# Routed experts in a two-layer transformer kernel: the first two pairs of expert weights loaded and split ahead of the flag, split weights in four places

## The chip, the cores and the metric

The kernel runs on one core of one Trainium2 chip. The metric is the device time of one execution in microseconds. TensorE multiplies matrices, ScalarE, VectorE and GpSimd work element by element, and SyncE starts transfers. Each engine takes its instructions in the order in which they are written and waits at semaphores for the others.

## The reference, cut to what matters

The input is 32 batches of 256 tokens with 128 features. Each batch passes attention, a mixture of experts, linear attention and a feed-forward network, each followed by a sum with its input and a layer norm:

```python
x = _layernorm(x + _L0_attn_ref(x, Q, K, VO))          # 16 heads
x = _layernorm(x + _L0_ffn_ref(x, router_w, w_gate, w_up, w_down, ws_gate_up, ws_down))
x = _layernorm(x + _L1_attn_ref(x, Wqkv, Wout, bout))  # linear attention
x = _layernorm(x + _L1_ffn_ref(x, w1_w, w1_s, w2_w, w2_s, h1_w, h1_s, h2_w, h2_s, w3_w, w3_s))
```

The change is in the mixture of experts: 64 experts, the 8 best of each token, and a capacity of 64 tokens for each expert over the whole input, counted in the order of the tokens. A token beyond it gets nothing from that expert:

```python
pos = jnp.cumsum(onehot, axis=0)[jnp.arange(N), flat_e] - 1
valid = pos < C                                         # C = 64
g = jnp.einsum('ecd,edf->ecf', xb, w_gate); u = jnp.einsum('ecd,edf->ecf', xb, w_up)
y = jnp.einsum('ecf,efd->ecd', silu(g) * u, w_down)     # F = 96
```

So after the first batches all experts are full, and only the shared expert (`ws_gate_up`, `ws_down`) is left.

## The kernel before, in words

The 32 batches run through a software pipeline written out by hand for each engine. One iteration handles four batches at once: `a` in attention, `b` in the end of attention, the experts and linear attention, and `c` and `d` in the two parts of the feed-forward network. `pipeline` (L73) writes the first three iterations out, puts the middle ones into a loop and writes the last four out. Within an iteration each engine has a list of steps, `at(b, routed)` and the like, and their order in that list is the order on that engine. Nothing reorders them.

Accuracy comes from splitting each float32 operand into a rounded high part and a remainder. ScalarE writes the high part (a Copy into `fp32r`), GpSimd or VectorE subtracts it from the original for the low part, and TensorE does three matmuls (`three`, L520) in place of one.

VectorE counts how many tokens each expert has taken (`places`, `liveness`) and writes `flag` (L1455): one while any expert has room. It also writes the experts' coefficients (L1457) and signals `coef_sb`. Each engine then reads `flag` into a register in its own step `routed` (on SyncE `experts_in`, L326) and branches. In the branch with experts the 64 experts are done as 32 pairs, in a loop of eight turns of four pairs `l` = 0 to 3:

- SyncE loads each pair's gate and up weights (192 KB) into one of four places of `wgu_in` (L334), signalling `rw_ld[l]`, once the low part of the pair four earlier is done (`rlo_sb`).
- ScalarE rounds it (`high`, L1023) into one of two places of `wguh`, `l % 2`, signalling `rhi_sb`. After each `tanh` of a pair it rounds the pair two ahead.
- GpSimd subtracts (`low`, L411, called at L420) into one of two places of `wgul`, signalling `rlo_sb`.
- TensorE multiplies (`gate_up`, L642), transposes the hidden values of two pairs (`turn_hidden`, L652) and multiplies by the down weights (`down`, L664).
- VectorE makes the hidden values out of tanh and products (L1362, L1370).

The two places of `wguh` and `wgul` lie in the tiles `a1h` and `a1l`, which the feed-forward network uses at other times of the iteration; `a2h` and `a2l` are its next pair of tiles. In the other branch each engine only raises the semaphores that the branch with experts would have raised.

Ahead of the first `gate_up` TensorE waits for four things of batch `b + 1` (L637 to L640), among them the exponentials of its fifth pair of heads (`ex_sb`, 10).

The steps around `routed` that the prediction speaks of: on ScalarE `ffn_copy` (L1172), `y_high` 5 (L998), the exponentials of pairs 3 and 4, `x3_high` (L1131, L1132), `routed`, `y_high` 6; on GpSimd `a3_low`, `routed`, `inverse_std` 3 (L405, L407), `centre`, `scale`, `x3_low`; on VectorE `ffn_sum` (L1529), `y_low` 5 (L1301), `x3_ready` (a normalization, L1344), the row maxima of pair 5 (L1307), `routed`, `moe_sum` (L1467), `y_low` 6. TensorE's `guard` (L560) of a pair needs that pair's `y_low`.

## Time and profile before

| | before |
|---|---|
| median of 3 runs | 2210.74 us |
| lowest, highest | 2207.14, 2212.94 us |
| the profiled execution's own time | 2211.96 us |
| its span, first to last instruction | 2210.2 us |
| mean granted TensorE clock | 0.982 |
| TensorE busy (matmuls) | 2123.5 us, 96% |
| VectorE busy | 1476.9 us, 67% |
| ScalarE busy | 1432.2 us, 65% |
| GpSimd busy | 714.3 us, 32% |

The busy times are sums over the whole span. The chain of work that ended last runs over TensorE for 87% of the span. The weights of the routed experts are loaded 128 times (32 pairs in each of 4 iterations), so 4 of the 32 iterations take the branch with experts, between about 95 and 555 us, and 28 don't. The profile's times are of that one execution.

### The profile page before, as it was taken

To read this page: it belongs to the slowest core of one execution; us is meant where nothing else is said; L and a number is where in the kernel's file an instruction comes from. 1 tells how busy PE (TensorE), PEld (TensorE's weight loads), DVE (VectorE), ACT (ScalarE), POOL (GpSimd) and SP (SyncE) were. 2 spreads that over 40 slices of the span, in tenths; PEclk is the share of its full clock that TensorE was granted. 3 is DMA by queue.
4 is the path that set the end of the run, shared out by engine and by line. 5 is a ranking of instruction groups with operands and counts; after the bars stand their busy time and mean duration, and the time that the engine had idled before them with its cause. 6 is when DMAs were issued, how large, how long until landed. Compare 5 with 4: busy or idle time off the path is not lost.

```text
span 2210.2 us, 58290 instructions
## 1 busy us (share of the span) xinstructions
PE 2123.5 (96%) x18891; PEld 1958.4 (89%) x18891; DVE 1476.9 (67%) x4957; ACT 1432.2 (65%) x2982; POOL 714.3 (32%) x989
## 2 busy tenths in 40 slices
PE   7899999999999999999999999999999999999965
PEld 6698998989999999999999999999999999999855
DVE  6576767767666667666666766666666766666641
ACT  5364666666676666666666667666667676667643
POOL 3141433424233323333333333333333333332233
PEclk9999999999999999999999999999999999999976
DMA  3140403214000000000000000000000000000000
GB/s 110 40 134 21 140 24 105 75 56 121 6 6 8 8 8 8 8 8 8 8 8 8 8 8 8 8 8 8 8 8 8 8 8 7 6 8 8 4 4 5
DMA packets 54291, 57.76 MB, mean 26 GB/s; under 512 B 5872, under 2 KB 51664, under 8 KB 54096
## 3 DMA queue, kind: packets, MB, share of 16 engines
q1 hardware_dynamic: 44880, 43.26, 6.7%
q10 hardware_dynamic: 9216, 12.59, 1.9%
q14 instruction: 157, 1.29, 0.2%
q8 instruction: 38, 0.62, 0.1%
HBM read 51.63 MB, written 4.19 MB: 25 GB/s over the span
## 4 chain that ended last, share of the span: by engine, by line
PE 87%; issue 5%; DVE 4%; ACT 2%; POOL 1%; DMA 0%; ACTq 0%; POOLq 0%; SPq 0%; PEld 0%; DVEq 0%; PEldq 0%
PE OO L615 20%; PE S L576 8%; PE S L585 6%; PE F L814 5%; PE F L817 5%; PE M L671 4%; PE Y L560 4%; PE Y L522 3%; PE Y L524 3%; PE Y L523 3%; PE S L522 3%; PE S L523 2%; PE S L524 2%; PE OO L522 2%; PE OO L524 2%
## 5 line engine op out<-in xcount | busy, mean ns | idle before, releaser
L615 PE MATMUL OO<-V,Ex 128*128 128x129 f32 x4096 | 525.5, 278 | 8.1 <-issue 5.8
L615 PEld LDWEIGHTS OO<-V,Ex 128*128 128x128 f32 x4096 | 488.5, 193 | 12.2 <-issue 8.6
L1011 ACT ACTIVATE Ex<-S 128x512 f32<-128x512 f32 x512 | 297.5, 594 | 202.8 <-PE S L585 199.6
L1324 DVE SCALAR_TENSOR_TENSOR acc<-OO,rden,acc 128x128 f32<-128x128 f32 x960 | 281.7, 344 | 9.4 <-DVE rden L1313 0.3
L1307 DVE TENSOR_REDUCE negm<-Y 128x2 bf16<-128x512 f32 x256 | 176.7, 690 | 162.6 <-PE G L560 157.0
L411 POOL TENSOR_TENSOR a2l<-FF,a2h 128x512 fp32r<-128x512 f32 x128 | 163.3, 1287 | 323.4 <-ACT a2h L1168 267.5
L1301 DVE TENSOR_TENSOR yl<-Y,yh 128x512 fp32r<-128x512 f32 x256 | 175.5, 686 | 119.3 <-ACT yh L998 119.0
L998 ACT ACTIVATE yh<-Y 128x512 fp32r<-128x512 f32 x256 | 153.1, 598 | 74.4 <-PE Y L524 49.7
L411 POOL TENSOR_TENSOR a1l<-wgu_in,a1h 128x384 fp32r<-128x384 f32 x128 | 129.3, 1011 | 183.1 <-ACT a1h L1023 183.1
L585 PE MATMUL S<-ident_bf,negm 128*128 128x128 bf16 x2048 | 184.8, 221 | 0.0
L1307 DVE TENSOR_REDUCE negm<-G 128x2 bf16<-128x512 f32 x256 | 174.5, 681 | 0.1
L576 PE MATMUL S<-yh 64*128 64x256 f32 x1024 | 162.5, 311 | 0.0
L522 PE MATMUL Y<-xh,QKh 128*128 128x256 f32 x512 | 150.6, 294 | 11.2 <-DVE xl L1289 6.5
L1148 ACT ACTIVATE FF<-F,sh 128x256 f32<-128x256 f32 x248 | 104.0, 472 | 84.3 <-PE F L817 81.2
L585 PEld LDWEIGHTS S<-ident_bf,negm 128*128 128x128 bf16 x2048 | 123.4, 98 | 33.7
L1148 ACT ACT_TABLE_LOAD x90 | 115.5, 1283 | 50.7 <-issue 49.6
L576 PE MATMUL S<-yh,yl 64*128 64x256 f32 x1024 | 145.7, 278 | 0.0
L576 PE MATMUL S<-yl,yh 64*128 64x256 f32 x1024 | 145.6, 277 | 0.0
L524 PE MATMUL Y<-xh,QKl 128*128 128x256 f32 x512 | 144.9, 283 | 0.0
L523 PE MATMUL Y<-xl,QKh 128*128 128x256 f32 x512 | 144.4, 282 | 0.0
L1011 ACT ACT_TABLE_LOAD x87 | 111.6, 1283 | 37.4 <-PE S L585 36.4
L411 POOL TENSOR_TENSOR a1l<-FF,a1h 128x256 fp32r<-128x256 f32 x128 | 96.2, 760 | 117.4 <-ACT a1h L1143 117.4
(269 smaller groups left out, 6008.6 us busy)
## 6 DMA issues: line engine op xcount, KB each, us to landing
wgu_in<-in_wgu SPq DMA_DIRECT2D x128, 192.0 KB, 2.3
wd_in<-in_wd ACTq DMA_DIRECT2D x64, 192.0 KB, 2.5
xT_in<-in_xT SPq DMA_DIRECT2D x32, 128.0 KB, 2.0
x_res<-in_x SPq DMA_DIRECT2D x32, 128.0 KB, 2.1
out<-yout SPq DMA_DIRECT2D x32, 128.0 KB, 1.8
stage_in<-in_h SPq DMA_DIRECT2D x8, 256.0 KB, 3.1
FF<-in_qk SPq DMA_DIRECT2D x4, 256.0 KB, 4.8
stage_in<-in_vo SPq DMA_DIRECT2D x4, 256.0 KB, 6.4
```

Of the source, the lines that this page charges most:

```text
L411: nc.gpsimd.tensor_tensor(out, full, hi.bitcast(F32), ALU.subtract).then_inc(done.sem, 1)
L522: mm(out, wh, mh, start=True, stop=False)
L523: mm(out, wh, ml, start=False, stop=False)
L524: return mm(out, wl, mh, start=False, stop=True)
L576: mm(S[j][:, uc * T:(uc + 1) * T], keys(k_half, p, j, u), queries(q_half, p, j, every), start=(uc == 0 and k_half is yh and q_half is yh), ...
L585: ins = mm(S[j][:, c:c + P], negm[:, p % 2, j, tc:tc + 1].to_broadcast([P, P]), ident_bf[:], start=False, stop=(uc == TC - 1 and tc == TC ...
L615: ins = mm(O[j][:, tc * T:tc * T + D + 1], Ex[:, p % 2, j, c:c + P], V[:, uc, h, :], start=(uc == 0), stop=(uc == TC - 1))
L1011: act_do(Ex[:, p % 2, j, :], S[j][:], ACT.Exp, scale=SCALE).then_inc(ex_sb.sem, 1)
L1148: ins = act_do(out[:, f * T:(f + 1) * T], B[:, j * T:(j + 1) * T], ACT.Gelu, scale=scales[:, f:f + 1])
L1301: v.tensor_tensor(yl[:, p % 2, :], Y[:], yh[:, p % 2, :].bitcast(F32), ALU.subtract)\
L1307: v.tensor_reduce(negm[:, p % 2, j, :], (Y, G)[j][:].rearrange("p (c u) -> p c u", c=TC), AX.X, ALU.max, negate=True).then_inc(negm_sb.sem, 1)
L1324: v.scalar_tensor_tensor(out=acc[:, tc, :], in0=O[j][:, tc * T:tc * T + D], scalar=rden[:, j, tc:tc + 1], in1=(x_res if h == 0 else acc)[: ...
```

## The change

The splits get four places in place of two: `wguh` and `wgul` become lists whose entries 0 and 1 lie in `a1h`/`a1l` and 2 and 3 in `a2h`/`a2l`; all users index them by `l`. In every iteration, with or without experts, SyncE loads the first four pairs at its beginning (`first_experts`); ScalarE rounds the first two right after `ffn_copy` (`first_high`); and GpSimd subtracts these two ahead of `routed` (`first_low`). The branch with experts then starts at pair 4 on SyncE and at pair 2 on ScalarE and GpSimd, and ScalarE rounds the pair four ahead after each tanh. In the branch without experts SyncE waits for its loads and ScalarE for GpSimd's low parts, and the counts are raised by what is left. TensorE waits for the exponentials of the fifth pair after the first `gate_up` in place of before it, and waits once more for `xl_sb` in `v_piece`.

```diff
@@ -205,7 +205,10 @@
-        wguh, wgul = (a[:, 0:2 * 4 * FX].rearrange("p (s n) -> p s n", s=2) for a in (a1h, a1l))
+        def wgu_slots(a):
+            return [a[:, i * 4 * FX:(i + 1) * 4 * FX] for i in range(2)]
+
+        wguh, wgul = wgu_slots(a1h) + wgu_slots(a2h), wgu_slots(a1l) + wgu_slots(a2l)
@@ -327,15 +330,22 @@
                 with sp.If(on > 0):
-                    with sp.Fori(0, GROUPS // 2) as it:
+                    with sp.Fori(1, GROUPS // 2) as it:
                         for l in range(4):
 
-                            wait(sp, rlo_sb, b, it * 4 + l - 3)
+                            sp.wait_ge(rlo_sb.sem, rlo_sb.value(b, it * 4 + l - 3))
...
                 with sp.Else():
                     for slot in rw_ld:
-                        sp.sem_inc(slot.sem, slot.per)
+                        sp.wait_ge(slot.sem, slot.value(b, 16))
+                        sp.sem_inc(slot.sem, slot.per - 16)
+
+            def first_experts(b):
+
+                for l in range(4):
+                    wait(sp, rlo_sb, b, l - 3)
+                    sp.dma_start(wgu_in[:, l, :], A["wgu"][l]).then_inc(rw_ld[l].sem, 16)
@@ -359,6 +369,7 @@
                 if more:
                     at(a, next_xT)
+                at(b, first_experts)
                 at(b, experts_in)
@@ -413,13 +424,22 @@
                 with pool.If(on > 0):
-                    with pool.Fori(0, E // 8) as it:
+                    for l in range(2, 4):
+                        wait(pool, rhi_sb, b, l + 1)
+                        low(wgul[l], wgu_in[:, l, :], wguh[l], rlo_sb)
+                    with pool.Fori(1, E // 8) as it:
                         for l in range(4):
 
                             wait(pool, rhi_sb, b, it * 4 + l + 1)
-                            low(wgul[:, l % 2, :], wgu_in[:, l, :], wguh[:, l % 2, :], rlo_sb)
+                            low(wgul[l], wgu_in[:, l, :], wguh[l], rlo_sb)
                 with pool.Else():
-                    pool.sem_inc(rlo_sb.sem, PAIRS)
+                    pool.sem_inc(rlo_sb.sem, PAIRS - 2)
+
+            def first_low(b):
+
+                for l in range(2):
+                    wait(pool, rhi_sb, b, l + 1)
+                    low(wgul[l], wgu_in[:, l, :], wguh[l], rlo_sb)
@@ -492,6 +512,7 @@
                 at(d, a3_low, 1)
+                at(b, first_low)
                 at(b, routed)
@@ -589,6 +610,8 @@
                 uc, nb = n // 4, n % 4
+                if n == 0:
+                    pe.wait_ge(xl_sb.sem, xl_sb.value(a))
@@ -636,7 +659,6 @@
                         wait(pe, negm_sb, b + 1, 12)
-                        wait(pe, ex_sb, b + 1, 10)
                         wait(pe, comb[1], b + 1, 6)
...
                     gate_up(0, 0)
+                    if not (isinstance(b, int) and b == NB - 1):
+                        wait(pe, ex_sb, b + 1, 10)
                     groups(0, True, False)
@@ -1051,18 +1075,16 @@
                         for l in range(4):
                             tanh(it, l)
-                            if l < 2:
-                                high(it, l + 2)
-                            elif not last:
-                                high(it + 1, l - 2)
+                            if not last:
+                                high(it + 1, l)
...
                     down_weights(0, 0)
-                    high(0, 0)
-                    high(0, 1)
+                    for l in range(2, 4):
+                        high(0, l)
@@ -1073,7 +1095,14 @@
-                    act.sem_inc(rhi_sb.sem, PAIRS)
+                    wait(act, rlo_sb, b, PAIRS)
+                    act.sem_inc(rhi_sb.sem, PAIRS - 2)
+
+            def first_high(b):
+
+                for l in range(2):
+                    wait(act, rw_ld[l], b, 16)
+                    act_do(wguh[l], wgu_in[:, l, :], ACT.Copy).then_inc(rhi_sb.sem, 1)
@@ -1224,6 +1253,7 @@
                 at(d, ffn_copy)
+                at(b, first_high)
                 at(a, y_high, 5)
```

## Rows read from the trace of the kernel before

**Rows 1.** Stretch without experts: busy us (instructions) by engine, clock, DMA share, GB/s
```profile
1000.00:1050.00 50.00, 49.66 (x462) 45.65 (x462) 34.50 (x113) 32.37 (x67) 16.78 (x26) 1.00 0.03 9
```

**Rows 2.** Timeline, third expert block's start: start, duration, engine, line, out<-in, [idle before]
```profile
347.92 0.68 DVE L1307 TENSOR_REDUCE negm<-G 128x2 bf16<-128x512 f32 x1
...
349.30 0.94 ACT L1023 ACTIVATE a1h<-wgu_in 128x384 fp32r<-128x384 f32 x2
...
349.89 1.96 POOL L411 TENSOR_TENSOR a1l<-wgu_in,a1h 128x384 fp32r<-128x384 f32 x2 [8.18 <-ACT a1h L1023]
...
351.14 0.66 PE L522 MATMUL Y<-a1h,x1h 128*128 128x384 f32 x1 [2.96 <-POOL a1l L411]
...
352.48 0.33 ACT L1032 ACTIVATE FF<-Y 128x192 f32<-128x192 f32 x1 [2.25 <-PE Y L524]
...
356.49 0.49 PE L659 MATMUL OO<-ident,FF 128*128 128x128 f32 x3
```

**Rows 3.** Timeline, the same two steps in the first and second expert blocks
```profile
100.01 0.94 ACT L1023 ACTIVATE a1h<-wgu_in 128x384 fp32r<-128x384 f32 x2 [0.73 <-issue]
...
107.19 0.49 PE L659 MATMUL OO<-ident,FF 128*128 128x128 f32 x3
...
220.52 0.94 ACT L1023 ACTIVATE a1h<-wgu_in 128x384 fp32r<-128x384 f32 x2
...
228.34 0.49 PE L659 MATMUL OO<-ident,FF 128*128 128x128 f32 x3
```

**Rows 4.** Busy by stretch: starts of two expert blocks, and the tail
```profile
101.60:105.20 3.60, 3.35 (x11) 3.38 (x12) 0.94 (x4) 1.16 (x4) 1.20 (x3) 0.53 0.41 112
221.20:228.00 6.80, 5.64 (x17) 5.16 (x18) 2.84 (x12) 2.49 (x8) 3.49 (x4) 0.50 0.36 99
2117.00:2129.00 12.00, 8.30 (x63) 7.00 (x62) 5.38 (x23) 6.30 (x13) 4.12 (x5) 1.00 0.00 1
```

**Rows 5.** Timeline of VectorE in the expert loop at full clock
```profile
255.33 0.62 DVE L1362 SCALAR_TENSOR_TENSOR FF<-FF,S 128x192 f32<-128x192 f32 x2 [0.30 <-ACT FF L1032]
255.87 0.98 DVE L1370 SCALAR_TENSOR_TENSOR FF<-FF,coef,S 128x96 f32<-128x96 f32 x4
```

**Rows 6.** Timeline of an iteration without experts, around the branch
```profile
1059.60 0.48 ACT L1172 ACTIVATE fT<-F,s 128x256 f32<-128x256 f32 x1
1060.69 0.60 ACT L998 ACTIVATE yh<-Y 128x512 fp32r<-128x512 f32 x1 [0.61 <-PE Y L524]
...
1061.69 0.67 DVE L1301 TENSOR_TENSOR yl<-Y,yh 128x512 fp32r<-128x512 f32 x1
...
1062.45 0.57 DVE L1344 TENSOR_SCALAR x<-res,mv,rstd 128x128 f32<-128x128 f32 x2
...
1065.81 0.42 DVE L1467 TENSOR_TENSOR res<-M,x 128x256 f32<-128x256 f32 x1 [0.44 <-issue]
...
1066.63 0.60 ACT L998 ACTIVATE yh<-Y 128x512 fp32r<-128x512 f32 x1 [0.50 <-issue]
...
1067.26 0.69 DVE L1301 TENSOR_TENSOR yl<-Y,yh 128x512 fp32r<-128x512 f32 x1 [0.22 <-ACT yh L998]
...
1068.09 0.38 PE L560 MATMUL Y<-yh 64*128 64x256 f32 x1
```

**Rows 7.** ScalarE's queue by line: first, last of five signals; ns, first to last start
```profile
L1072 ACTq EVENT_SEMAPHORE  x1: 17/17/17, 1066.2 to 1066.2; - x1
...
L1076 ACTq EVENT_SEMAPHORE  x1: 17/17/17, 1066.5 to 1066.5; - x1
```

**Rows 8.** Timeline of the tail; instances of y's low half (ns min/median/max)
```profile
2117.40 1.28 POOL L411 TENSOR_TENSOR a2l<-FF,a2h 128x512 fp32r<-128x512 f32 x1
...
2117.47 1.55 DVE L1344 TENSOR_SCALAR x<-acc,mv,rstd 128x128 f32<-128x128 f32 x2 [1.08 <-POOL rstd L407]
...
L1301 DVE TENSOR_TENSOR yl<-Y,yh x256: 629/691/694, 16.3 to 2100.9; 128x512 fp32r<-128x512 f32 x128
```

**Rows 9.** DMA issues by line: count, KB each, median us to landing
```profile
wgu_in<-in_wgu SPq DMA_DIRECT2D x128, 192.0 KB, 2.3
```

More of the change, by code:

```diff
@@ L648, in gate_up @@
                             t = slice(c * P, (c + 1) * P)
-                            three(banks[c][:, 0:4 * FX], x1h[:, t], x1l[:, t], wguh[:, l % 2, :], wgul[:, l % 2, :])\
+                            three(banks[c][:, 0:4 * FX], x1h[:, t], x1l[:, t], wguh[l], wgul[l])\
                                 .then_inc(rgu_ps.sem, 1)
@@ L1022, in high @@
                         wait(act, rw_ld[l], b, it * 16 + 16)
-                        act_do(wguh[:, l % 2, :], wgu_in[:, l, :], ACT.Copy).then_inc(rhi_sb.sem, 1)
+                        act_do(wguh[l], wgu_in[:, l, :], ACT.Copy).then_inc(rhi_sb.sem, 1)
                     def tanh(it, l):
@@ L1075, in experts @@
                         act.sem_inc(slot.sem, slot.per)
-                    act.sem_inc(rhi_sb.sem, PAIRS)
+                    wait(act, rlo_sb, b, PAIRS)
[3 more added lines that the diff above has]
+                    wait(act, rw_ld[l], b, 16)
+                    act_do(wguh[l], wgu_in[:, l, :], ACT.Copy).then_inc(rhi_sb.sem, 1)
             def halves(full, hi, done):
```

## The prediction

> **What bounds the kernel now.** I read the busy time by stretches first. In a late stretch in which no experts run, TensorE is busy for 49.66 of 50 us at the full granted clock, VectorE for 34.5, ScalarE for 32.4 and GpSimd for 16.8 [rows 1]. So TensorE's own work sets the pace, and time comes from two sources only: removing idle TensorE time, or adding it by making another engine late. The second view is the timeline where the expert block starts in the third of the four iterations that run it [rows 2]. The reader should see a 2.96 us hole of TensorE before the first gate-up matmul at 351.14, ended by GpSimd's low half; that hangs on ScalarE's rounding at 349.30, which comes after the flag. Then TensorE reaches the first turn (the transposes of the hidden values) at 356.49. The other expert blocks look alike [rows 3]. The third view is the granted clock [rows 4]: right after the stall it is at the lower of its two levels (1.2 of 2.4 GHz, shown as about 0.5), for 6.8 us in the second block and about 3.4 us in the first.
>
> **What the change removes.** I count from H, the start of ScalarE's first rounding after the flag (100.01, 220.52 and 349.30), to the start of the first turn (107.19, 228.34 and 356.49): 7.18, 7.82 and 7.19 us [rows 2, 3]. The fourth block isn't listed; I take it as the third.
>
> With the change pairs 0 and 1 are split before the flag. H stays, since ScalarE gets there behind the same exponentials, its flag and its down-weight DMA, and now rounds pairs 2 and 3 at that place. TensorE starts the first gate-up as soon as the last row maximum is there (347.92 + 0.68 = 348.6 in the third block, so a stall of some 0.5 us in place of 2.96 [rows 2]). But the first turn needs the hidden values of pairs 0 and 1, and these go through ScalarE and VectorE. From H: two roundings, 0.94 (tanh can start at 0.9) [rows 2]; tanh of the first half 0.33 and a hand-over of about 0.13 (an estimate) give 1.36 [rows 2]. VectorE needs 0.54 until it can begin the products and then four of these in 0.98, that is 0.31 each and 0.22 apart, so 0.90 until the next pair may start [rows 5]: pair 0 takes 0.54 + 0.90 = 1.44, and pair 1's first half is complete after another 0.54 + 0.22 + 0.31 = 1.07. Together 3.87, with TensorE's weight load and start 4.0. TensorE will have three gate-ups behind it by then and wait about 1.2 us: the new wait that replaces the old one, on VectorE in place of GpSimd. Saved are 7.18 - 4.03 = 3.15, 7.82 - 4.03 = 3.79, 3.16 and again 3.1, together **13.2 us**. GpSimd's low halves of pairs 2 and 3, 1.96 us for two from H + 0.6 [rows 2], end at H + 1.6 and H + 2.6, in time for gate-ups 2 and 3. The sum holds only if the two short stalls (0.5 and 1.2 us) leave the clock at its upper level. The nearest row: over 12 us of the tail TensorE is busy for only 8.3, in many short stalls, and the granted clock stays 1.00 [rows 4]. If a drop follows nonetheless, it costs at most 1.7 us a block (3.4 us at half rate). I take none. The wait for the fifth exponential pair moves behind the first gate-up; TensorE reaches it about 1.1 us later than before, so it costs nothing.
>
> Inside the loop I take nothing: a rounding still follows each tanh and a low half each rounding, so ScalarE's and GpSimd's work per pair is the same, and four slots only add distance. I bound it at a gain of 3 us.
>
> **What it adds, in all iterations.** In 28 of 32 no experts run; there the prefetched work is pure addition.
>
> SyncE: four more loads of 192 KB at the start of each iteration, behind the next xT load, landing 2.3 us after issue [rows 9]; they are used over 30 us later, and DMA engines are 3% busy [rows 1]. Its branch without experts gets four waits that are long met, and behind it stands only the load of the next x. Cost 0; if that cover went, the same 2.3 us would show at the rounding.
>
> ScalarE: two roundings behind the copy of the FFN's result. The copy starts at 1059.60, takes 0.48, and the next rounding of y starts at 1060.69 after 0.61 us of idleness [rows 6]. Two roundings need about 0.86, so y's rounding moves from 1060.69 to some 1060.84 and ends near 1061.43. VectorE takes it up at 1061.69, behind its statistics [rows 6], so 0.15 is hidden by 0.26; a cover shorter by 0.1 would cost 28 x 0.1 = 2.8 us.
>
> ScalarE's branch without experts now also waits for GpSimd's count, which is complete at about 1062.6, four microseconds earlier than needed. What counts is the instruction itself: the branch's signals run from 1066.2 to 1066.5 on ScalarE's queue and the rounding of y (pair 6) starts right behind, at 1066.63, with "issue" as the end of 0.50 us of idleness [rows 6, 7]. VectorE waits for that (0.22 us), and TensorE's guard at 1068.09 for VectorE [rows 6]. This path has no slack. Five signals in about 0.3 us make 0.06 to 0.08 each; an address calculation and a wait I put at 0.1 (bounds: 0.04, one merged instruction, and 0.2, three). 27 x 0.1 = **2.7 us lost**.
>
> GpSimd: two low halves of 1.0 us, from about 1060.6 to 1062.6, ahead of its flag load. Queued behind them are the output's inverse deviation, its centring and scaling, and x3's low half, for which TensorE's first FFN gate-up waits; in the steady stretch GpSimd is idle two thirds of the time [rows 1] and catches up: 0. In the last iteration, in the tail, nothing covers a shift of that queue; bounds 0 and 0.5, I take 0.2.
>
> The new low halves can also meet VectorE. A row shows that this matters: in the tail two normalizations of 0.3 us each took 1.55 us, having started while a GpSimd subtraction of 1.28 us ran [rows 8]. Here the second low half ends within 0.2 us after the normalization at 1062.45 would start, and VectorE has 0.44 us idle before 1065.81 [rows 6], which absorbs it: cost 0. y's low half, which lies under both new subtractions, took 694 ns at most in 256 instances [rows 8]. The Trainium skill's page "SBUF — State Buffer" (section "SBUF: two separate sides") says that VectorE and GpSimd share one pair of ports as an exclusive lock for a whole instruction, though only for VectorE operations in a two-port mode or with two SBUF inputs; by that rule the normalization blocks and y's low half, which reads PSUM and SBUF, doesn't. The trace agrees on both, and the sum would be the same by the rule.
>
> **Sum.** -13.2 + 2.7 + 0.2 = -10.3. The profiled execution took 2211.96 us (span 2210.2), 1.2 above the median of 2210.74; I take the change from the median: **2200.5 us**.
>
> **Rivals.**
> A, the clock still falls after the shorter stalls in each block: 4 x 1.7 = 6.8 more, 2207. For it: every one of the starts did so; against it: rows 4. Chance 0.17.
> B, less is lost: ScalarE's wait costs 0.04 and the slower parts of later blocks gain from the earlier halves: 2200.5 - 1.6 - 2 = 2197. Chance 0.13.
> C, slower: the new low halves block VectorE. If y's low half (pair 5) had to wait until the second low half ends at about 1062.6 in place of starting at 1061.69, TensorE's guard would be 0.9 later: 27 x 0.9 = 24, and the time 2225. It decides from 0.4 us an iteration (10.3 / 27); below that it only eats the gain. For it: the 1.55 us row; against it: the 694 ns row. Chance 0.06; for a part of it (0.15 to 0.4 us on the path), 2205 to 2211, 0.12.
> D, the prefetch brings nothing, since the first gate-up waits for something else (flag, row maximum): 2213 with the additions. Against it: the row maximum is done 2.5 us before TensorE starts [rows 2]. Chance 0.03.
> The forecast has the remaining 0.49.
>
> **Chances.** Something about 0.3% (6.6 us) can be told from no change here, so faster means under 2204.1, slower over 2217.4. Faster: forecast 0.47 of its 0.49, B 0.13, a little of A: 0.64. Slower: C and a little of D, 0.07. The rest, 0.29, is within. The range takes in B, the forecast and A: 2196 to 2208.
>
> **What would show it.** Right: first turn 4.0 us after the first post-flag rounding in all four blocks; TensorE's idle time before it about 0.5 + 1.2, the second ended by VectorE; granted clock 1.00 there; period without experts longer by 0.1 us, at the guard of pair 6. Wrong: a half-clock stretch at the blocks' starts (A), y's low half longer than 0.7 us or starting later (C), or a period longer by 0.3 us or more.

## The result, and the profile after

| | before | after |
|---|---|---|
| median of 4 runs each | 2211.84 us | 2196.47 us (2194.66 to 2198.92) |
| ratio | 1 | 0.9927, 95% interval 0.9914 to 0.9940 |
| profiled execution's span | 2210.2 | 2192.9 |
| mean granted clock | 0.982 | 0.985 |

The change takes 15.4 us (0.7%) in the medians and 17.3 us between the two profiled executions. The prediction had the direction and the mechanism at the blocks' starts, but only 10.3 us. Its 2200.5 us is 4 us too high, and even its low end of 2196 lies a little above what the ratio makes of the earlier median (0.9927 x 2210.74 = 2194.6).

The page of the kernel after, its parts 1, 3 and 6:

```profile
PE 2113.9 (96%) x18890; PEld 1949.5 (89%) x18891; DVE 1479.2 (67%) x4957; ACT 1453.9 (66%) x3038; POOL 768.0 (35%) x1045
...
q1 hardware_dynamic: 61008, 65.29, 10.0%
...
q8 instruction: 38, 0.62, 0.1%
...
wgu_in<-in_wgu SPq DMA_DIRECT2D x240, 192.0 KB, 2.4
```

The 56 roundings and 56 subtractions that were added (28 iterations, two each) make ScalarE 21.7 and GpSimd 53.7 us busier, and the pair loads rise from 128 to 240. TensorE's busy time falls by 9.6 us with one matmul less on record: part of what disappeared was not idle time but matmuls at the lower clock.

The start of the third expert block after the change, by the timeline (start, duration, engine, line, out<-in, [idle before]); it answers to [rows 2]:

```profile
342.15 0.41 PE L543 MATMUL Y<-a1h,x1h 128*128 128x384 f32 x1 [0.52 <-DVE negm L1337]
...
342.75 0.94 ACT L1047 ACTIVATE a2h<-wgu_in 128x384 fp32r<-128x384 f32 x2
...
343.35 1.97 POOL L422 TENSOR_TENSOR a2l<-wgu_in,a2h 128x384 fp32r<-128x384 f32 x2 [4.15 <-ACT a2h L1047]
...
343.59 0.31 ACT L1056 ACTIVATE FF<-Y 128x192 f32<-128x192 f32 x1
...
345.25 0.42 PE L543 MATMUL Y<-a2h,x1h 128*128 128x384 f32 x1 [0.77 <-DVE FF L1400]
...
345.99 0.98 DVE L1400 SCALAR_TENSOR_TENSOR FF<-FF,coef,S 128x96 f32<-128x96 f32 x4
...
346.58 0.55 PE L681 MATMUL OO<-ident,FF 128*128 128x128 f32 x3
```

The 2.96 us hole ended by GpSimd is now one of 0.52 us ended by the row maximum. The first gate-up starts 0.60 us before ScalarE's first rounding after the flag (H) and no longer 1.84 us behind it. A new wait of 0.77 us for VectorE's products stands before the third gate-up. From H to the turn it takes 3.83 us, where it took 7.19.

The same two steps in the first, second and fourth blocks, by the timeline of the kernel after; the first two pairs answer to [rows 3]:

```profile
99.75 0.94 ACT L1047 ACTIVATE a2h<-wgu_in 128x384 fp32r<-128x384 f32 x2 [0.74 <-issue]
...
103.59 0.55 PE L681 MATMUL OO<-ident,FF 128*128 128x128 f32 x3
...
217.83 0.94 ACT L1047 ACTIVATE a2h<-wgu_in 128x384 fp32r<-128x384 f32 x2
...
221.67 0.55 PE L681 MATMUL OO<-ident,FF 128*128 128x128 f32 x3
...
469.05 0.94 ACT L1047 ACTIVATE a2h<-wgu_in 128x384 fp32r<-128x384 f32 x2
...
473.04 0.55 PE L681 MATMUL OO<-ident,FF 128*128 128x128 f32 x3 [0.19 <-DVE FF L1400]
```

Busy time by stretch (columns as in [rows 1]) of the kernel after: the steady stretch of [rows 1], the four starts, and eight microseconds of the tail:

```profile
1000.00:1050.00 50.00, 49.77 (x464) 45.82 (x463) 33.37 (x111) 36.46 (x71) 17.21 (x25) 1.00 0.07 22
98.00:104.00 6.00, 4.38 (x27) 3.52 (x24) 4.11 (x17) 4.39 (x13) 3.65 (x4) 1.00 0.48 140
216.00:222.00 6.00, 4.65 (x30) 3.86 (x28) 4.18 (x18) 4.93 (x14) 3.56 (x4) 1.00 0.45 133
341.60:347.00 5.40, 4.06 (x22) 3.34 (x21) 3.60 (x15) 4.58 (x14) 3.65 (x4) 1.00 0.33 88
467.60:473.50 5.90, 4.45 (x27) 3.52 (x25) 4.03 (x16) 4.91 (x15) 3.84 (x4) 1.00 0.34 86
...
2072.00:2080.00 8.00, 6.09 (x65) 5.66 (x64) 5.51 (x19) 3.30 (x7) 2.31 (x5) 1.00 0.40 120
```

The clock stays at the upper level at all four starts. The tail's row has a counterpart of before, in which it doesn't:

```profile
2088.00:2096.00 8.00, 6.05 (x44) 5.76 (x44) 3.95 (x15) 2.66 (x6) 2.23 (x4) 0.79 0.08 22
```

An iteration without experts after the change, by the timeline; it answers to [rows 6]:

```profile
1044.94 0.47 ACT L1201 ACTIVATE fT<-F,s 128x256 f32<-128x256 f32 x1
...
1045.32 0.93 ACT L1105 ACTIVATE a1h<-wgu_in 128x384 fp32r<-128x384 f32 x2
...
1045.91 1.96 POOL L422 TENSOR_TENSOR a1l<-wgu_in,a1h 128x384 fp32r<-128x384 f32 x2 [2.08 <-ACT a1h L1105]
...
1047.03 0.67 DVE L1331 TENSOR_TENSOR yl<-Y,yh 128x512 fp32r<-128x512 f32 x1
...
1051.92 0.60 ACT L1022 ACTIVATE yh<-Y 128x512 fp32r<-128x512 f32 x1 [0.44 <-issue]
...
1053.38 0.38 PE L581 MATMUL Y<-yh 64*128 64x256 f32 x1
```

Everything is counted from the copy of the FFN's result (1044.94 here, 1059.60 before). y's low half (pair 5) starts 2.09 us behind it, as before (1061.69 - 1059.60), so the two new roundings are hidden. The rounding of pair 6 starts at 6.98, before at 7.03, and TensorE's guard at 8.44 in place of 8.49. The path whose lengthening I had priced at 0.1 us became 0.05 us shorter. The distance of the same copy over 26 iterations shows it in the sum, first after, then before:

```profile
589.68 0.47 ACT L1201 ACTIVATE fT<-F,s 128x256 f32<-128x256 f32 x1
...
2067.53 0.47 ACT L1201 ACTIVATE fT<-F,s 128x256 f32<-128x256 f32 x1
```

```profile
604.23 0.48 ACT L1172 ACTIVATE fT<-F,s 128x256 f32<-128x256 f32 x1
...
2083.44 0.48 ACT L1172 ACTIVATE fT<-F,s 128x256 f32<-128x256 f32 x1
```

1477.85 against 1479.21: 1.36 us gained in 26 iterations, where 2.6 were to be lost. One iteration of the changed kernel took 57.30 us, which no row explains; the median of those between is 56.84 us, and 56.91 before.

**Where the 17.3 us lie** (differences of such starts between the two traces, after minus before):

| stretch | predicted | measured |
|---|---|---|
| H to first turn, four blocks (7.18, 7.82, 7.19, 7.14 to 3.84, 3.84, 3.83, 3.99) | -13.2 | -13.8 |
| start of the kernel, and between the blocks | 0 | +0.2 |
| first to last turn, blocks 1 to 3 | 0 | +0.6 |
| first to last turn, block 4 (64.10 to 62.59) | 0 | -1.5 |
| 26 iterations without experts | +2.6 | -1.4 |
| tail: the stretch at the lower clock near 2090 | 0 | -1.6 |
| rest of the tail | +0.3 | +0.2 |
| sum | -10.3 | -17.3 |

### The profile page after: what moved, and what is told of

The parts are those of the page before. It is cut to its first block, busy times and chain, and to the rows that moved or that the text cites. A ratio compares the mean times of both kernels' runs of the same rounds, so it can differ in the third digit from the quotient of the medians.

```text
span 2192.9 us, 58625 instructions
## 1 busy us (share of the span) xinstructions
PE 2113.9 (96%) x18890; PEld 1949.5 (89%) x18891; DVE 1479.2 (67%) x4957; ACT 1453.9 (66%) x3038; POOL 768.0 (35%) x1045
## 4 chain that ended last, share of the span: by engine, by line
PE 88%; DVE 4%; issue 4%; ACT 3%; POOL 1%; ACTq 0%; DMA 0%; SPq 0%; DVEq 0%; PEld 0%; POOLq 0%; PEldq 0%
PE OO L638 21%; PE S L597 8%; PE S L606 6%; PE F L838 5%; PE F L841 5%; PE M L693 4%; PE Y L581 4%; PE Y L543 3%; PE Y L545 3%; PE Y L544 3%; PE S L543 3%; PE S L545 2%; PE S L544 2%; PE OO L543 2%; PE OO L545 2%
## 5 line engine op out<-in xcount | busy, mean ns | idle before, releaser
L422 POOL TENSOR_TENSOR a1l<-wgu_in,a1h 128x384 fp32r<-128x384 f32 x120 | 119.2, 1004 | 139.2 <-ACT a1h L1105 85.4
L838 PE MATMUL F<-a1h,h1h 128*128 128x256 f32 x496 | 131.6, 295 | 2.7 <-DVE FF L1553 1.5
```

The lines of the kernel that those rows point to most:

```text
L422: nc.gpsimd.tensor_tensor(out, full, hi.bitcast(F32), ALU.subtract).then_inc(done.sem, 1)
L838: mm(o, wh[:, w], mh[:, t], start=first, stop=False, skip_group_check=True)
```

## The experiments

**Four places alone.** The kernel before with entries 2 and 3 in `a2h` and `a2l`, the order unchanged.

```diff
-        wguh, wgul = (a[:, 0:2 * 4 * FX].rearrange(...) for a in (a1h, a1l))
+        wguh, wgul = wgu_slots(a1h) + wgu_slots(a2h), wgu_slots(a1l) + wgu_slots(a2l)
```

> The kernel before, with the split weights in four places in place of two and nothing else: same order of roundings, nothing ahead of the flag. Theory 1 (places alone give nothing; ScalarE's and GpSimd's work per pair is the same): time within 1 us of before, 2211 to 2213, the fourth expert block 64.1 us from its first to its last turn as before, period of an iteration without experts 56.90 us. Rival (more places are what shortened the fourth block from 64.1 to 62.6 us): 62.6 us here too, time 1.5 us below before.

Measured: 2212.17 us against 2212.28, ratio 0.9995 (0.9984 to 1.0006). The block lengths from first to last turn (61.13, 61.01, 61.75, 64.16) and the distance of 56.88 us between iterations are those of before. The places by themselves bring nothing, as expected.

**The prefetch with two places.** The changed kernel with `wgu_slots(a1h) * 2` and `wgu_slots(a1l) * 2` and, in the loop, the old order of roundings.

```diff
-        wguh, wgul = wgu_slots(a1h) + wgu_slots(a2h), wgu_slots(a1l) + wgu_slots(a2l)
+        wguh, wgul = wgu_slots(a1h) * 2, wgu_slots(a1l) * 2
...
-                            if not last:
-                                high(it + 1, l)
+                            if l < 2:
+                                high(it, l + 2)
+                            elif not last:
+                                high(it + 1, l - 2)
...
-                    for l in range(2, 4):
-                        high(0, l)
                     pairs(0, True, False)
```

> The changed kernel with two places of split weights in place of four: the first two pairs are still loaded, rounded and split ahead of the flag, but after the flag ScalarE begins with the tanh of pair 0 and rounds pairs 2 and 3 after it, as the kernel before did. Theory 1 (the prefetch is all that counts, places bring nothing, and the two roundings ahead of the first tanh cost): the first turn comes about 0.5 us earlier in each block than in the changed kernel, fourth block 62.6 us from first to last turn, time about 2194.5. Rival (four places matter): the fourth block is back at 64.1 us, or TensorE waits for GpSimd ahead of the third gate-up; time 2196.5 or more.

Measured: 2196.16 us, ratio 0.9934 (0.9917 to 0.9951), which is the changed kernel's within the intervals. From the flag's load to the turn it takes 4.95, 4.79, 4.79 and 5.04 us, with four places 5.11, 4.87, 4.85 and 5.02 (before: 8.45, 8.85, 8.21 and 8.23). The prefetch alone gives the whole gain in time, and the four places can be left out. Two things came out otherwise than expected. The first turn comes 0.06 to 0.16 us earlier than with four places and not 0.5, and in the fourth block 0.02 later. And the fourth block takes 63.37 us, neither the 62.6 nor the 64.1 us that the two theories gave: four places with their order of roundings are worth 0.8 us there, and they cost 0.4, 0.3 and 0.3 us in the first three blocks (60.92, 60.86 and 61.61 against 61.35, 61.12 and 61.90), so that it cancels in the time.

**The additions without the use.** The kernel before, with the early loads, two roundings and two subtractions in every iteration into places that nobody reads, and one more wait in ScalarE's branch; the branch with experts still rounds and subtracts pairs 0 and 1 itself.

```diff
+                    wait(act, il_sb, b, 2)
                     act.sem_inc(rhi_sb.sem, PAIRS)
...
+            def first_high(b):
+
+                for l in range(2):
+                    wait(act, rw_ld[l], b, 16)
+                    act_do(idle_h[l], wgu_in[:, l, :], ACT.Copy).then_inc(ih_sb.sem, 1)
...
+                    wait(pool, ih_sb, b, l + 1)
+                    low(idle_l[l], wgu_in[:, l, :], idle_h[l], il_sb)
```

> The kernel before plus only what the change adds to all iterations: four loads at the beginning, two roundings and two subtractions of the first two pairs ahead of the flag, into places that nobody reads, and one more wait of ScalarE in the branch without experts. With experts the first two pairs are rounded and split again after the flag. Theory 1 (the forecast's price: the wait costs 0.1 us an iteration): period without experts 57.00 in place of 56.90, and 1 us for two collisions of VectorE's coefficients with the new subtractions in the first two expert iterations: 2211.8 + 2.7 + 1.0 = 2215.5. Rival (the additions are free, as the changed kernel's period of 56.84 suggests, and may even shift ScalarE's branch to a better place): period 56.84 to 56.90, time 2211 to 2213.

Measured: 2210.52 us, ratio 1.0001 (0.9987 to 1.0015). So the additions cost nothing that the interval of 3 us either way can show, and the steady iterations take 56.84 us, as in the changed kernel, and not the 57.00 of theory 1. The fourth block becomes shorter here too, 63.33 us from first to last turn in place of 64.10, although the order of the roundings is the old one (timeline of this kernel):

```profile
486.00 0.49 PE L676 MATMUL OO<-ident,FF 128*128 128x128 f32 x3
...
549.33 0.55 PE L676 MATMUL OO<-ident,FF 128*128 128x128 f32 x3
```

On ScalarE's queue the first copy of the transposed values then starts 1.16 us behind a turn in the middle of the loop and no longer 1.23, with the same instructions on record ahead of it.

The trace shows one place where the additions hurt. In the first two iterations with experts they meet VectorE's coefficients (timeline of this kernel):

```profile
93.22 1.97 POOL L421 TENSOR_TENSOR a2l<-wgu_in,a2h 128x384 fp32r<-128x384 f32 x2 [11.42 <-ACT a2h L1100]
93.58 1.66 DVE L1482 TENSOR_SCALAR coef<-place,wrec 128x64 f32<-128x64 f32 x2
...
95.89 0.38 PE L577 MATMUL Y<-yh 64*128 64x256 f32 x1 [0.52 <-DVE yl L1326]
```

In the kernel before the same two instructions take 0.41 us and TensorE doesn't wait there (timeline of before):

```profile
94.66 0.41 DVE L1457 TENSOR_SCALAR coef<-place,wrec 128x64 f32<-128x64 f32 x2
```

The changed kernel has the same 1.66 us at 93.80 and TensorE the same 0.52 us. Of the 1.66 us one instruction took 0.70 and the other 1.04, in place of 0.24 and 0.25, and each began while a subtraction of 1 us ran and ended 0.05 us behind it. The Trainium skill bears this out: by "VectorE: DVE Perf Modes" (section "Mode 2×_2P — use both read ports for one tensor") a float32 `tensor_scalar` from SBUF to SBUF uses both ports, and by "SBUF — State Buffer" (section "SBUF: two separate sides") such an instruction and a GpSimd one exclude each other for their whole length.

**What the clock cost.** Matmuls that keep TensorE busy while it waits, ahead of the first gate-up; the gate-up overwrites their product. First 14 of them in all four blocks, the fourth of which lies in the looped code:

```diff
+                    fill = w_split["w1"][0]
+                    for _ in range(14):
+                        mm(Y[:, 0:4 * FX], x1h[:, 0:P], fill[:, 0:4 * FX], start=True, stop=True)
                     gate_up(0, 0)
```

> The kernel before, with 14 matmuls of 384 columns (about 2.5 us) that TensorE does in each expert block just ahead of the first gate-up, into a bank that the gate-up overwrites; the first gate-up waits for GpSimd's low half as before. Theory 1 (part of the gain at the blocks' starts is the clock, and it falls because TensorE stands still for 3 us): the granted clock stays 1.00 at all four starts, the time from ScalarE's first rounding after the flag to the first turn falls from 7.2 (7.8 in the second block) to about 5.8 us, and the kernel takes 6 us less than before, about 2205.5. Rival (the whole gain is the earlier split, the clock costs nothing because VectorE's chain sets the first turn): 7.2 us stay 7.2, and the time stays at 2211 to 2212.

Measured: 2541.05 us, ratio 1.1485 (1.1444 to 1.1526). This was not expected, and the time says nothing about the clock. At the four starts the filler did what was expected: 4.27, 4.27, 4.29 and 4.34 us from the first gate-up to the turn (before 5.34, 5.98, 5.35 and 5.42) at the upper clock. But the iterations without experts, which never execute the new instructions, take 69.7 us in place of 56.9 (mean of 24), with holes of TensorE of 2.1 to 3.8 us, three in nearly each of them, ended by "issue". The page's part 3, a hole in TensorE's timeline (1031.27 to 1034.55) and the clock behind it, by stretch:

```profile
q8 instruction: 254, 4.16, 0.7%
```

```profile
1034.55 0.58 PE L615 MATMUL OO<-V,Ex 128*128 128x129 f32 x1 [3.27 <-issue]
```

```profile
1034.20:1041.00 6.80, 4.01 (x17) 3.72 (x18) 0.00 (x0) 1.28 (x1) 0.00 (x0) 0.50 0.02 4
```

The queue that carries instructions moved 4.16 MB in 254 packets; before and after the change it is 0.62 MB in 38. The 216 more are 8 for each of 27 passes of the loop, 16.4 KB apiece: 131 KB are fetched anew each time, since 28 instructions (14 matmuls and 14 weight loads) were added to TensorE's loop. The Trainium skill's page "Advanced Engine Details and Errata" (section "ISA Cache") gives TensorE 128 KB in lines of 16 KB; the run agrees with both figures.

So again, with 11 matmuls in the first three blocks only, which are written out:

```diff
+                    if isinstance(b, int) and b < NB - 1:
+                        fill = w_split["w1"][0]
+                        for _ in range(11):
+                            mm(Y[:, 0:4 * FX], x1h[:, 0:P], fill[:, 0:4 * FX], start=True, stop=True)
```

> The kernel before with the filler again, shorter (11 matmuls, about 2 us) and only in the first three expert blocks, which are written out, so that TensorE's loop body for the middle iterations stays as it was. Theory 1 (clock): no half-clock stretch at the first three blocks, first gate-up to first turn 4.3 us in place of 5.3, 6.0 and 5.3, the fourth block unchanged; no refetching of instructions, so the period without experts is 56.90 again; 3.5 to 4 us less than before, about 2208.5. Rival (the 330 us of the first filler run had another cause than the loop's length): the period is again about 70 us.

The three starts with filler and the fourth without, by stretch:

```profile
101.00:105.00 4.00, 3.14 (x18) 2.82 (x17) 2.85 (x12) 2.29 (x7) 2.61 (x3) 1.00 0.37 102
220.20:224.40 4.20, 3.35 (x19) 3.03 (x19) 2.89 (x12) 2.33 (x7) 2.75 (x3) 1.00 0.35 102
347.20:351.30 4.10, 3.25 (x19) 2.93 (x18) 2.89 (x12) 2.33 (x7) 2.65 (x3) 1.00 0.33 98
476.20:479.50 3.30, 3.23 (x11) 2.72 (x10) 1.87 (x7) 1.64 (x6) 1.17 (x2) 0.50 0.42 119
```

The iterations without experts take 56.88 us again and the instruction queue moves 38 packets, so the rival fell: it was the longer loop that cost the 330 us. From first gate-up to turn it takes 4.39, 4.30 and 4.29 us. Against before, the clock had cost 1.0, 1.7 and 1.1 us, and by the first filler kernel 1.1 in the fourth block: together 4.8 of the 13.8 us that the starts gained. The other 9 are the prefetch itself. The total says less: 2211.2 us, ratio 1.0001 (0.9991 to 1.0011), where 3.5 us less were to be seen. In the profiled execution the lead of 5.3 us at the third copy of the FFN's result (598.94 against 604.23) is given back for the most part in the tail, where two intervals take 51.99 and 42.26 us in place of 50.86 and 39.13. The kernel with four places alone has 51.10 and 42.54 there, with the same ScalarE and TensorE work as before. In both a TensorE hole of 3.39 and 2.99 us, ended by "issue", stands where before has one of 0.97 us ended by GpSimd. The sum of the two intervals is 89.99 us before, 88.63 after, and between 87.95 and 94.25 over the kernels with a steady period near 57 us. So a single profiled execution says little about the tail; whether it wanders from kernel to kernel or from execution to execution I did not settle. The gain of 3.5 us is thus seen in the starts alone and isn't confirmed by the time.

**A second wait in the branch.** The changed kernel with its added wait written twice.

```diff
                     wait(act, rlo_sb, b, PAIRS)
+                    wait(act, rlo_sb, b, PAIRS)
```

> The changed kernel with a second, already met wait in ScalarE's branch without experts, next to the one that the change added. Theory 1 (the way from the flag over ScalarE's branch to the rounding of y of pair 6 has no slack; one more queue instruction costs its 0.08 us there): period 56.91 to 56.92 in place of 56.84, 2 us more than the changed kernel. Rival (the period is set elsewhere, and the branch is hidden): 56.84, no change.

Measured: 2197.59 us, ratio 0.9944 (0.9922 to 0.9965); the iterations take 56.85 us, 0.01 more in the mean and 0.03 in the median, where theory 1 had 0.07 to 0.08. On ScalarE's queue the two waits and the last signal are one instruction of 38 ns in place of 17:

```profile
L1100 ACTq EVENT_SEMAPHORE  x1: 38/38/38, 1051.2 to 1051.2; - x1
```

The rounding of pair 6 starts 7.00 us behind the FFN copy in place of 6.98, so the 0.02 is passed on. The time, 1.1 us above the changed kernel's, can't decide between 0 and 2 us; the rows do. A wait that joins its neighbour is all but free; what the change's wait costs is the calculation of its value (`FUSED_REGOPS`, 77 ns from its start to the next instruction).

**A wait ahead of the flag.** That left the question why the path became shorter. The queue shows a candidate: before the change an address calculation for the wait in `x3_high` stands between the exponentials and the load of the flag, and after it there is none (line, instruction, count, ns, start; before, then after):

```profile
L1130 ACTq ALU_OP  x1: 35/35/35, 1065.0 to 1065.0; - x1
...
L1018 ACTq TENSOR_LOAD <-flag x1: 276/276/276, 1065.2 to 1065.2; - x1
```

```profile
L1042 ACTq TENSOR_LOAD <-flag x1: 279/279/279, 1050.4 to 1050.4; - x1
```

The load starts 5.59 us behind the FFN copy before and 5.46 after. The test puts a wait that is long met in that place of the changed kernel:

```diff
             def x3_high(c):
+                wait(act, kve_sb, c, 1)
```

> The changed kernel with one more wait on ScalarE's queue, long met (kve_sb of batch c), between the last exponentials and the rounding of x3, ahead of the load of the flag. It asks whether what stands on ScalarE's queue ahead of the flag load is on the path to the rounding of y (pair 6) and TensorE's guard: in the changed kernel one address calculation less stands there than before (the load starts at 5.455 us behind the start of the FFN copy in place of 5.586), and I take this for the cause of the 0.06 us that an iteration without experts has become shorter. Theory 1, every instruction there delays the flag and the rounding by its own price: an instruction of 0.02 to 0.08 us, the load at +5.48 to +5.54, y's rounding at +7.00 to +7.06, the period 56.86 to 56.92 in place of 56.84, the time 0.5 to 2.2 us above the changed kernel's 2196.5, that is 2197 to 2199. Theory 2, something else holds the load (the flag itself or a semaphore), so that an instruction ahead of it is hidden: the load at +5.455, y's rounding at +6.98, the period 56.84, no change. Then the 0.06 us needs another cause.

Measured: 2199.5 us, ratio 0.9947 (0.9930 to 0.9963), 3.0 us above the changed kernel, though the two intervals overlap, so that the rows count for more. The timeline, to be read against the one of after above:

```profile
1046.67 0.48 ACT L1202 ACTIVATE fT<-F,s 128x256 f32<-128x256 f32 x1
...
1053.78 0.60 ACT L1022 ACTIVATE yh<-Y 128x512 fp32r<-128x512 f32 x1 [0.57 <-issue]
...
1055.23 0.38 PE L581 MATMUL Y<-yh 64*128 64x256 f32 x1 [0.18 <-DVE yl L1332]
```

The rounding starts 7.11 us behind the copy, 0.13 later, the guard 8.56, 0.12 later, and 26 iterations take 1481.0 us, 0.12 more each (590.74 to 2071.76). What stands on ScalarE's queue ahead of the flag load passes to TensorE in full, and its price was 0.11 to 0.13 us, above the 0.08 that I allowed for at most. The calculation that disappeared is worth as much (0.13), the one that came is worth 0.08, and the difference is the 0.05 us gained. This test used a wait, not a calculation; that the calculation itself cost 0.13 us is read from the start of the load. Why the compiled program no longer needs the calculation there can't be read from a trace; the kernel with the additions alone lost it too. This kernel also has a longer fourth block than the changed one, 63.25 against 62.59 us, though nothing in it was edited: the copy of the transposed values is again 0.07 us later.

**The down weights on SyncE.** The changed kernel's fourth block, whose loop addresses by register, became 1.5 us shorter, and I took ScalarE's queue for the cause: it holds the start of the down-weight transfer (0.34 us) and its address calculations between the tanhs and the copies that TensorE waits for. This kernel lets SyncE issue them.

```diff
+                    def down_in(it, half):
+                        wait(sp, rd_ps, b, it * 2 + half - 1)
+                        sp.dma_start(wd_in[:, half, :], ...).then_inc(rwd_ld[half].sem, 16)
...
-                        if half == 0:
-                            down_weights(it, 1)
-                        elif more:
-                            down_weights(it + 1, 0)
```

> The changed kernel with the loads of the down weights issued by SyncE in place of ScalarE (the issue and its address calculations leave ScalarE's queue). Theory 1 (the fourth expert block is slow because its loop computes addresses in ScalarE's queue between the tanh and the copies of the transposed values, and the change shortened it by one such calculation): fourth block 61.0 to 61.5 us from first to last turn in place of 62.6, the others 61.0 to 61.9 as they are or 0.3 less; about 1.5 us less than the changed kernel, and the post-flag start 0.2 us earlier. Rival (the fourth block is slow for another reason, such as TensorE's own queue): 62.6 stays.

Measured: 2188.62 us, ratio 0.9900 (0.9878 to 0.9921). The fourth block's first and last turn in this kernel, 60.86 us apart:

```profile
472.04 0.54 PE L701 MATMUL OO<-ident,FF 128*128 128x128 f32 x3 [0.19 <-DVE FF L1412]
...
532.90 0.55 PE L701 MATMUL OO<-ident,FF 128*128 128x128 f32 x3
```

It took 62.59 in the changed kernel and 64.10 before, and the first three blocks take 60.8 now too. So ScalarE's queue, with the transfer's start and its calculations, was the cause of the excess; which of the two weighs more isn't shown. The whole is 7.8 us below the changed kernel, where 1.5 were expected: in the traces 3.7 us come from the four blocks and 3.4 from the steady iterations. There the branch without experts loses two signals on ScalarE's queue, and its first signal also comes 0.23 us sooner behind the branch (0.21 us in place of 0.44). The rounding of pair 6 and the guard, behind the copy at 1040.82:

```profile
1047.39 0.60 ACT L1042 ACTIVATE yh<-Y 128x512 fp32r<-128x512 f32 x1
...
1049.13 0.38 PE L601 MATMUL Y<-yh 64*128 64x256 f32 x1
```

The rounding starts at 6.57 in place of 6.98, 0.41 us earlier, but the guard at 8.31 in place of 8.44, and the iterations take 56.71 us, 0.13 less. VectorE no longer waits for ScalarE here, and TensorE has no idle time left ahead of the guard (0.11 us before the change, 0.05 after it). So the path has no slack in the direction of loss, and only some 0.13 us in the direction of gain.

**All that helped, in one kernel.** Two places, down weights on SyncE, and the two first roundings one step earlier (ahead of `y_high` 4) in the iterations that have no FFN part, to keep GpSimd away from the coefficients.

```diff
+                if d is None:
+                    at(b, first_high)
                 at(a, y_high, 4)
...
-                at(b, first_high)
+                if d is not None:
+                    at(b, first_high)
```

> A combination: two places of split weights, the first two pairs split ahead of the flag, ScalarE starting with the tanh of pair 0 after it, down weights issued by SyncE, and in the first two expert iterations (where no batch is in the last stage) the two early roundings one step earlier, so that GpSimd's subtractions don't meet VectorE's coefficients. Theory 1: no coefficient operation over 0.5 us and no 0.5 us stall of TensorE's guard of pair 5 in the first two expert iterations (1 us), first turns 0.5 us earlier than in the changed kernel, fourth block 61.0 to 61.5 us: about 2193.0. Rival (these gains don't add up since VectorE's chain sets the first turn in any case): 2196.

Measured: 2184.66 us, ratio 0.9888 (0.9866 to 0.9910), 11.8 us below the changed kernel and 8 below theory 1, which put the fourth block at 61.0 to 61.5 us and foresaw no gain in the steady iterations. Against the kernel with that move alone (2188.62) the intervals overlap, so a further gain isn't shown by the time. No coefficient instruction takes more than 0.25 us. The blocks take 60.63, 60.64, 60.63 and 60.69 us from first to last turn, and the iterations 56.71. From the flag's load to the first turn it takes 4.94, 4.77, 4.76 and 4.99 us, 0.03 to 0.17 less than in the changed kernel and not 0.5.

## Why the prediction was too small

**Block starts: right.** H to turn was put at 4.03 us and took 3.83 to 3.99, and VectorE's steps in it agree: 1.43 us for pair 0 where 1.44 was put. TensorE's two stalls were put at 0.5, for the row maximum, and 1.2, for VectorE, and are 0.52 to 0.69 and 0.61 to 0.86 with the releasers named. The second stands ahead of the third gate-up, which needs the banks of pair 0 back from VectorE, and not behind it ahead of the turn; the turn's time isn't changed by that. The clock stays up, so rival A fell, and rival D with it. That the starts gain by splitting alone and not by the places was shown by the two-place kernel.

**Steady iterations: the step that failed.** It is the term "27 x 0.1 = 2.7 us lost". I took +0.1 us for "an address calculation and a wait" on the path to pair 6's rounding. That delays on this path arrive is right: 0.02 us of wait and 0.12 ahead of the flag did. Of the 0.41 us that the down weights on SyncE took away, only 0.13 arrived. The price was about right as well, 0.08. What was missing is that the change also removes something in front of it, an address calculation of 0.13 us, and that I bounded this term from below at 0.04, not below nothing. Over 26 iterations the term was +2.6 and is -1.4 us, 4.0 of the 7.0 us missed. Rival B had the sign of the miss, not its cause.

**Inside the blocks: bounded, not sized.** I took 0 and bounded the gain at 3 us. It was 1.5 in the fourth block and -0.6 in the other three. The down weights on SyncE show that ScalarE's queue limits the register-addressed loop. Only about half of the 1.5 us is the new order's, which has 8 calculations fewer on that queue between first and last turn (129 in place of 137): with the old order the fourth block takes 63.37 (two places) and 63.33 us (additions alone), with the new one 62.59. The other half, about 0.1 us in every second turn, is there in these two kernels without the new order and is gone in the one with the wait ahead of the flag. It came and went without an edit in the block, and its cause stays open.

**VectorE and GpSimd: a wrong pair of instructions.** Rival C looked at y's low half and the normalization, and in the steady iterations neither is touched (0.67 and 0.57 us, as before). It was the coefficients' instruction that waited, in two iterations, for 0.5 us of TensorE's time each: an actual cost, and far too small for C. That it is this overlap is borne out by the combined kernel, where the subtractions come earlier and the instruction keeps its 0.25 us. I had read rows of the steady iterations only, and there the coefficients are done (at 1045.7 in the changed kernel) before the subtraction begins (1045.91). With the rest it cancels in the second line of the table.

**Tail.** 1.6 us of the traces' difference is one stretch at the lower clock that before has near 2090, behind a TensorE stall of 1.95 us, and after hasn't, behind one of 1.91 us. Such a stretch is there as well with four places alone, in the second filler kernel, with the wait ahead of the flag and with the down weights on SyncE, and it isn't in the four other kernels with the change's additions. So I count it to no part of the change. It is about as much as what lies between the traces' 17.3 and the medians' 15.4 us.

**The range.** It was drawn around terms that I had bounded on the side of loss. Without the tail's stretch the measured terms add up to -15.7 us, in line with the 15.4 of the medians.

## What to carry to other kernels

Where a branch's first work waits behind a load, a rounding and a subtraction, try doing the first pieces ahead of the branch. Here it cost nothing measurable in 28 iterations, on engines that are busy for a third and two thirds of the time, and it saved twice: the stall, and the lower clock behind it. On an engine whose idle time ends in "issue", price the queue itself, address calculations included, on both sides: what the change adds there and what it takes away ahead of the flag load. Read the queue in the trace of the changed program, also where nothing was edited: 0.13 us in the steady iterations and 0.07 us in the loop of the fourth block moved without an edit there. Before any instruction is added to a looped TensorE program, look at the instruction queue's bytes: 28 instructions too many cost 329 us here, where the change gains 15.

## What the runs showed of the hardware that wasn't expected

- 28 more instructions in TensorE's loop led to 131 KB of instructions being fetched in each pass: 12.8 us an iteration, through holes of 2.1 to 3.8 us, mostly three, and the lower clock behind them.
- A register calculation or a signal on ScalarE's queue took 0.08 us in the branch, and a calculation or a wait ahead of the flag load 0.11 to 0.13; a wait that joins the next semaphore instruction took 0.02.
- One VectorE `tensor_scalar` of 64 elements took 1.04 us in place of 0.25 beside a GpSimd subtraction, while y's low half, which reads PSUM, kept its 0.67 us beside the same subtraction.
- At one place of the tail TensorE stalls of 1.76, 1.95, 2.03, 2.14 and 3.02 us were followed by the lower clock in five kernels' profiles, and stalls of 1.73, 1.77, 1.77, 1.84 and 1.91 us weren't in five others. No row told me beforehand which it would be.
